# One-hots of the plain sum rounds: one comparison of two tensors for four tiles, in place of four of a tensor with a column

### What is the reference?

```python
def _sage_conv(x, src, dst, W_l, W_r, b):
    n = x.shape[0]
    msg_sum = jax.ops.segment_sum(x[src], dst, num_segments=n)
    deg = jax.ops.segment_sum(jnp.ones_like(dst, dtype=x.dtype), dst, num_segments=n)
    mean = msg_sum / jnp.maximum(deg, 1.0)[:, None]
    return mean @ W_l.T + b + x @ W_r.T
h = jax.nn.relu(_sage_conv(x, src, dst, W1_l, W1_r, b1))
out = _sage_conv(h, src, dst, W2_l, W2_r, b2)
...
x = _layernorm(x + _L3_gnn_ref(x, edge_index, ...), axis=-1)
```

### Which lines change?

Each half of `hot_sparse` compares the row of column numbers, repeated four times, with four columns of destinations, each repeated along 128 columns, in one `tensor_tensor` of 128 x 512. Before, it ran four `tensor_scalar` of 128 x 128. The data written and the signals stay the same.

```diff
                     if part == 0 and (not isinstance(g, int) or m.g0 + g >= 2):
                         dve.wait_ge(mx_sum, g * G + (m.g0 * G + TWO - G))
-                    for j in range(part * G // 2, (part + 1) * G // 2):
-                        ins = dve.tensor_scalar(oh(b, j), iota_f[:, :], local[:, bass.ds(n + j, 1)], None, ALU.is_equal)
+                    half = G // 2
+                    ins = dve.tensor_tensor(OH[:, b, part * half * P:(part + 1) * half * P].rearrange("p (j n) -> p j n", j=half),
+                                            mid(iota_f[:, :], half), last(local[:, bass.ds(n + part * half, half)], P), ALU.is_equal)
                     if part == 1:
                         ins.then_inc(mx_oh, 1)
```

### Where does the old version spend its time?

One profiled execution on the slowest core, in us unless ns is written; L12 is line 12 of the kernel. 1 busy time (PEld: TensorE's weight loads), 2 busy tenths in 40 slices (PEclk: granted clock), 3 DMA queues, 4 the chain that ended last, 5 costly groups with the idle time before them and its releaser, 6 DMA issues. The chain is left out here.

```text
span 6344.3 us, 119904 instructions
## 1 busy us (share of the span) xinstructions
PE 4533.7 (71%) x27080; PEld 3709.3 (58%) x27081; DVE 2761.6 (44%) x10683; ACT 1904.5 (30%) x4793; POOL 4416.5 (70%) x4559
## 2 busy tenths in 40 slices
PE   3488887878778886566666675565555888778886
PEld 3377777767777775455555555555554555555554
DVE  6643333333333332566666542222225554355543
ACT  0022222222222223444444441111114333243332
POOL 3067777757777773777777647777775777767777
PEclk6599999999999997566666688878887999989998
DMA  3066666642222211333333322111121222222222
GB/s 79 3 168 161 156 154 156 158 119 53 53 53 53 53 52 44 89 83 83 83 83 83 71 63 52 52 52 52 52 52 52 54 53 54 53 63 54 54 53 59
DMA packets 380915, 478.11 MB, mean 75 GB/s; under 512 B 123697, under 2 KB 293202, under 8 KB 380242
## 3 DMA queue, kind: packets, MB, share of 16 engines
q0 software_dynamic: 142336, 295.20, 18.3%
q1 hardware_dynamic: 233778, 174.99, 10.9%
q10 hardware_dynamic: 4128, 1.75, 0.1%
HBM read 447.41 MB, written 24.15 MB: 74 GB/s over the span
## 5 line engine op out<-in xcount | busy, mean ns | idle before, releaser
L1320 PE MATMUL PS<-ROOM 128*128 128x128 f32 x8320 | 1028.4, 282 | 130.6 <-ACT ROOM L942 130.6
L1320 PEld LDWEIGHTS PS<-ROOM 128*128 128x128 f32 x8320 | 972.9, 195 | 200.5 <-ACT ROOM L942 147.7
L942 ACT COPY ROOM<-PS 128x512 f32<-128x512 f32 x1040 | 609.7, 586 | 1390.5 <-PE PS L1330 1387.1
L777 POOL DMA_INDIRECT GB<-table,IDX x832 | 793.0, 953 | 316.6 <-issue 252.1
L747 POOL DMA_INDIRECT GB<-table,IDX x576 | 571.4, 992 | 217.5 <-issue 174.4
L1969 DVE TENSOR_TENSOR ROOM<-ROOM,PS 128x128 f32 x312 | 89.7, 288 | 1362.7 <-PE PS L1338 1359.0
L777 POOL DMA_INDIRECT GB<-in_x,IDX x416 | 402.8, 968 | 370.7 <-ACT IDX L923 234.0
L747 POOL DMA_INDIRECT ROOM<-table,IDX x544 | 519.1, 954 | 165.8 <-issue 164.9
L1330 PE MATMUL PS<-OH,GB 128*128 128x256 f32 (+1 forms) x1664 | 387.9, 403 | 314.4 <-DMA GB<-table,IDX 253.0
L1330 PEld LDWEIGHTS PS<-OH,GB 128*128 128x128 f32 x1664 | 326.4, 248 | 361.3 <-issue 288.2
L735 POOL DMA_INDIRECT GB<-table_gat,IDX x416 | 426.6, 1025 | 127.7 <-issue 124.2
(11 more groups left out here) (386 smaller groups left out, 8405.6 us busy)
## 6 DMA issues: line engine op xcount, KB each, us to landing
H<-one_over SPq DMA_DIRECT2D x416, 128.0 KB
ROOM<-one_over SPq DMA_DIRECT2D x416, 128.0 KB
ROOM<-local_row SPq DMA_DIRECT2D x104, 256.0 KB
GB<-table,IDX POOLq DMA_INDIRECT x1408
ROOM<-table,IDX POOLq DMA_INDIRECT x960
GB<-in_x,IDX POOLq DMA_INDIRECT x416
H<-in_x,IDX POOLq DMA_INDIRECT x416
H<-table,IDX POOLq DMA_INDIRECT x416
```

Source lines behind the costliest of these rows:

```text
L777: pool.indirect_dma_start(out=r.rows[c][:, j * P:(j + 1) * P], out_offset=None, in_=r.dram[:, :], in_offset=bass.IndirectOffsetOnAxis(ap=I ...
L942: act.copy(to.rearrange("p r (j d) -> p r j d", j=r.per), of.rearrange("p (j d r) -> p r j d", j=r.per, d=NEAR))\
L1320: ins = nc.tensor.matmul(PS[:, 4, 0:P], r.near[1 - b][:, t * P:(t + 1) * P], r.weights[:, t * P:(t + 1) * P], start=t == 0, stop=t == r.re ...
```

### How fast was the old version?

| | |
|---|---|
| measured time, median | 6336.8 us |
| time of the profiled execution | 6346.25 us |
| its span in the profile | 6344.3 us |
| busy: TensorE matmul / weight load | 4533.7 us (71%) / 3709.3 us (58%) |
| busy: VectorE / ScalarE | 2761.6 us (44%) / 1904.5 us (30%) |
| busy: GpSimd | 4416.5 us (70%) |
| gathers of the sum rounds | 4841.3 to 6297.4 us |
| one-hots of the sum rounds (L2335) | 1,120 operations, median 279 ns |

### Did it help?

The edit cost 0.55% of the run time.

The kernel with the change takes 6372.8 us (median of 5 runs, 6366.6 to 6383.0), the kernel before 6339.9 us beside it: a ratio of 1.0055, 95% interval 1.004 to 1.007. It is 33 us slower, inside the predicted range of 6,335 to 6,384 us, and 16 us above the predicted 6,357 us.

What follows compares the result with a forecast made beforehand. GpSimd's chain of gathers was taken to bound the two sum rounds. Held gathers cost 21 to 39 us, less some surplus of the old operations, about 20 us net, with VectorE's saving off the path: 6,357 us, range 6,335 to 6,384.

Steps and rivals of the forecast that it cites:

- GpSimd sets the pace: In the two plain sum rounds, a gather starts every 1.25 us; waits for staged indices cost 1.5 us in all.
- The saving on VectorE is off the path: Sum rounds: 280 comparisons replacing 1,120 save about 60 us of VectorE, giving perhaps 1 us at the rounds' ends.
- The form of the new operation holds gathers: Sum rounds: reading both inputs from SBUF may stall gathers, as one attention-stage gather took 1.72 us.
- the attention stage's long gathers have another cause: Strongest rival: two-tensor operations do not lengthen gathers; 6,335 us, no change; chance of within 0.2% 0.36.
- the 55 us of surplus in the attention stage: Attention-stage gathers' time over the median, 78 x 416 + 55 x 416 ns, spread over 208 operations, 0.26 us each.
- its lower bound: Sum rounds: price scaled by the square of operation length, 0.075 us each, 21 us for 280.
- its upper bound: Sum rounds: price scaled in proportion to operation length, 0.14 us each, 39 us for 280.
- What goes off for the old comparisons: Sum rounds: some gather surplus already caused by the old operations is subtracted from 21 to 39 us, leaving 20 us net.
- 20 us net: Sum rounds: estimated loss after subtracting the old operations' surplus, all on GpSimd's chain.
- the prediction's 21 to 39 us: Sum rounds: cost of 280 new operations in lengthened gathers, before subtracting the old operations' surplus.

### Why was the prediction right in its direction and too low in its size?

**The main cause.** The change made the kernel 33 us slower (6372.8 us against 6339.9 us) because each of the 280 new comparisons reads two tensors from SBUF, and a gather of GpSimd that begins inside such an operation stands still until the operation is over. With an operation of the same length (677 against 683 ns), output, count and signals but one input, the kernel took 6335.5 us, as fast as before. That operation was a reduction; but 118 gathers that began in the first 0.1 us of a two-input addition with one input in PSUM were not lengthened either, where 60 of 71 were with both inputs in SBUF. The gathers are the pace of the two sum rounds, so all that they lose is lost: their busy time rose from 1,090.5 to 1,124.3 us, and the waits ahead of them stayed the same (339.3 and 339.2 us of issue, 1.5 us for indices in both).

**GpSimd sets the pace: right.** The prediction said that a gather starts every 1.25 us and that waits for VectorE's side take almost nothing. After the change the median gather took 944 ns with 0.30 us of issue, as before, and the rounds grew by 34.9 us, of which the longer gathers are 33.8.

**The saving on VectorE is off the path: right.** It was put at about 60 us, from 0.65 us for the new operation against 0.87 us for four old ones. The new one took 0.683 us, a little more, and VectorE's busy time fell by 63.6 us. None of it shortened the kernel. The Trainium skill (VectorE: DVE Perf Modes, section "The TRN2 errata — SBUF-src ops pay a fixed extra latency per instruction") gives an fp32 `tensor_tensor` addition of N columns as (N+151)/0.96, which is 691 ns for 512. The comparison of this trace took 683 ns, close to it.

**The form of the new operation holds gathers: right.** It was read from one gather of 1.72 us in the attention stage, which ended 0.81 us after such an operation. In the changed kernel 95 gathers end so, and of 87 that began in the first 0.3 us of a comparison 86 were lengthened. The prediction left open whether the attention stage's long gathers have another cause. In the trace before the change, 70 gathers of that stage end 0.81 us after its long operation and hold 48.2 us of the 55.3 us of surplus; no experiment was made in that stage itself.

**How much: too low, from a wrong count.** This is the step that failed. The prediction spread the 55 us of surplus in the attention stage over 208 operations, two a batch, 0.26 us each. But that operation, a product of gathered rows and weights (L2120), runs once a batch, 104 times in all:

```profile
L2120 DVE TENSOR_TENSOR ROOM<-GB,ROOM x52: 1205/1217/1227, 2556.3 to 3619.2; 128x1024 f32<-128x1024 f32 x52
L2120 DVE TENSOR_TENSOR ROOM<-H,ROOM x52: 1206/1218/1260, 2576.3 to 3640.2; 128x1024 f32<-128x1024 f32 x52
```

So its price was 0.53 us each. Scaled to the 0.65 us of the new operation by the square of the length, as the prediction did for its lower bound, that gives 0.15 us, or 42 us for 280 of them, and not 21. In proportion to the length, its upper bound, it gives 0.28 us, or 79 us and not 39. Measured: 38.7 us in held gathers, 0.14 us each. The square is close; the proportion is twice too high. What goes off for the old comparisons was smaller than assumed too: they held 2.9 us of gathers, where 20 us net is 10 us under the middle of the prediction's 21 to 39 us. That the measured loss of 33 us lies between the prediction's 21 and 39 us is luck: with the right count the two bounds are 42 and 79 us.

Why the square fits can be estimated from these traces. A gather that begins x after the start of an operation of length L ends 0.81 us after it instead of 0.94 us after its own start, so it loses L - 0.13 - x. Gathers begin 0.76 times per us in both stages (832 in 1,096 us, 1,120 in 1,465 us, the pause between the rounds left out). If they began evenly in time, an operation would cost 0.76 x (L - 0.13)²/2: an estimated 0.45 us for 1.22 us, where the attention stage has 48.2/104 = 0.46 us, and 0.12 us for 0.68 us, where the changed rounds have 0.14 us. There the gathers did not begin evenly: 87 began in the first 0.3 us of a comparison, where the wait is longest, against an estimated 64 by even starts, and 51 in the rest of it, against 82.

**What the prediction did not see.** The length of one operation is not the only measure. With four short two-tensor comparisons in place of the long one the kernel still took 6358.2 us, 21 us over the kernel before, though a gather is often let in between two of them. With the change in the second half of each batch alone the kernel took 6347.3 us, 10 us more and not 16, since fewer gathers met a comparison (28 in the first 0.3 us of 140, against 87 of 280).

### What carries over to other kernels?

Where GpSimd's gathers set the pace, a VectorE operation is priced by what it does to them and not by its own time: look up the mean of the gathers against their median, and the end of the long ones against the end of the VectorE operation beside them. Here the distance between the two was 0.81 us for each held gather, and that pointed at the cause. Before a price is carried from one stage to another, count the operations in the trace: here a count of 208 in place of 104 halved the price. Merging small tensor-with-column operations into one of two SBUF tensors saved time on VectorE alone (63.6 us here). It may pay where VectorE is the limit, or where no gathers are under way; neither was tried.

### What did the runs show of the hardware that was not expected?

**A chain of two-tensor operations can hold one gather for over 10 us.** Such a gather stands in every trace, that of before too, at the start of each round. The timeline of before, GpSimd and then VectorE:

```profile
4849.88 11.24 POOL L747 DMA_INDIRECT GB<-table,IDX  x1 [0.30 <-issue]
...
4849.78 0.68 DVE L2357 TENSOR_TENSOR ROOM<-PACK,ROOM 128x512 bf16<-128x512 f32 x1
4850.38 0.68 DVE L2347 TENSOR_TENSOR PACK<-X,ROOM 128x512 f32<-128x512 f32 x1
...
4859.41 0.68 DVE L2357 TENSOR_TENSOR ROOM<-PACK,ROOM 128x512 bf16<-128x512 f32 x1
4860.02 0.28 DVE L2347 TENSOR_TENSOR PACK<-X,ROOM 128x128 f32<-128x128 f32 x1
```

Operations of 0.68 us follow each other every 0.60 us, with no break, and the gather ends at 4861.12, 0.82 us after the one at 4860.02 is over. That is 10.3 us above its 0.95 us, and the second round has one as long. That the chain is the cause is read from this distance alone. With the four short comparisons, too, most gathers got in between two operations and some did not; what decides it was not tried.

**A comparison of a tensor with a column can hold gathers too, but later in its run.** With one wide comparison of a tensor with a column (128 x 512, 480 ns) in place of the four short ones, the kernel took 6343.7 us. All 52 gathers that began 0.1 to 0.3 us into it were lengthened. Of the 22 that began in its first 0.1 us, 19 were not. With two tensors the first 0.1 us lengthened 39 of 40. The Trainium skill (SBUF — State Buffer, section "SBUF: two separate sides") has an operation in a 2-port mode hold the ports for the whole instruction. If this comparison is one, as its 480 ns against the 677 ns of a reduction of the same size suggest, the measurement decides: the first part of the instruction, as the profile draws it, lets a gather through.
